# A two-layer GRU with a mixture of experts: the state update as one scan from a ring in PSUM, the output scaling moved to VectorE

## The diff under test

With n - h from the tanh and the old state side by side, the new state is n + z * (h - n), one scan of three entries per element: n, then the factor -1 with the old state, then the factor z with n. The tanh is written twice, before and behind the old state, into a ring of eight states in a PSUM bank. The second sigmoid and the product of z and the old state are gone, and so are their signs and the factor on the state. The scaling by the gain is done by VectorE for four steps in one instruction. The bank of `p_misc` now holds the ring, so the output projection moves to `p_rz`, and the logits and the transposed tile to other columns of the bank that the down product writes. Parts of the conditioning are done some slots earlier.

```diff
@@ -60,6 +59,10 @@
 assert LAG == GROUP + 1
 PAD = (SPAN + 1) * B
 
+RING = 8
+STATE = 56
+PAD_LEFT = 4
+
 
 V_BIN, V_BGATE, V_BOUT, V_LNG, V_LNB, V_CB1, V_B1, V_CB2 = 0, 1, 2, 3, 4, 5, 6, 10
...
@@ -119,14 +122,9 @@
     return (s - 1) // SPAN % 2, (s - 1) % SPAN
 
 
-def by_gate(weights):
-    return weights[:, :, :].rearrange("p k (g d) -> p k g d", g=3)
-
-
-def misc_before(c):
-
-
-    return CHUNKS + (3 * c - 4 if c > 1 else 0) if isinstance(c, int) else c * 3 + (CHUNKS + 2 - 6)
+def state_slot(s):
+
+    return PAD_LEFT + STATE * ((s + 2) % RING)
 
 
...
@@ -143,10 +141,10 @@
 
 
 
-COND_PE = {-1: (0, 1), **{s: (2 * s - 14, 2 * s - 13) for s in range(8, 16)}, 17: (18,),
-           18: (19,), 20: (20, 21), 21: (22,), 22: (23,), 24: (24, 25), 25: (26, 27)}
-COND_DVE = {-1: (0, 1, 2), 16: (3,), 18: (4,), 22: (5,), 23: (6,), 26: (7, 8)}
-COND_POOL = 19
+COND_PE = {-1: (0, 1), **{s: (2 * s - 10, 2 * s - 9) for s in range(6, 14)}, 15: (18,),
+           16: (19,), 18: (20, 21), 19: (22, 23), 20: (24, 25), 21: (26, 27)}
+COND_DVE = {-1: (0, 1, 2), 14: (3,), 16: (4,), 19: (5,), 20: (6,), 21: (7, 8)}
+COND_POOL = 17
 
 
...
@@ -302,11 +295,12 @@
         n_at = p_n[:, :, 0:48 * SPAN].rearrange("p k (t l b a) -> p k t l b a", l=2, b=B, a=3)
         PRE = 48 * SPAN
         p_gu = ctx.enter_context(nc.psum_tensor("p_gu", [D, 2, 512], F32))
-        p_ym = ctx.enter_context(nc.psum_tensor("p_ym", [D, 2, 512], F32))
-        p_gate, p_up, p_y, p_misc = p_gu[:, 0, :], p_gu[:, 1, :], p_ym[:, 0, :], p_ym[:, 1, :]
-        mix_banks = [p_misc, p_up]
+        p_ys = ctx.enter_context(nc.psum_tensor("p_ys", [D, 2, 512], F32))
+        p_gate, p_up, p_y, state = p_gu[:, 0, :], p_gu[:, 1, :], p_ys[:, 0, :], p_ys[:, 1, :]
+        p_o, p_logits, p_turned = p_rz[:, 1, 256:256 + TOK], p_y[:, 128:128 + E], p_y[:, 256:256 + D]
+        mix_banks = [p_y, p_up]
         y_banks = p_rz[:, :, :].rearrange("p k (b t) -> p (k b) t", t=T)
-        ffn1_banks = [p_gu, p_n, p_ym, p_rz]
+        ffn1_banks = [p_gu, p_n, p_ys, p_rz]
         ffn2_banks = [p_rz[:, 0, :], p_rz[:, 1, :], p_n[:, 0, :], p_n[:, 1, :]]
 
...
@@ -536,6 +533,10 @@
                         pe.wait_ge(gate_read, CHUNKS * E)
                     elif blocks[0] == 0:
                         wait_count(pe, acc_ready, j)
+                        if s in (START, START + 6) and is_chunk(c - 1):
+                            pe.wait_ge(logits_taken, c)
+                        if s == START + 6 and is_chunk(c - 2):
+                            pe.wait_ge(turned_taken, c - 1)
                     if blocks[0] == 0:
                         pe.wait_ge(hidden_hi_ready, j + 1)
                         if in_drain(chunk, e):
@@ -544,8 +545,6 @@
                             pe.wait_ge(hidden_lo_pool, j + 1)
                         if isinstance(chunk, int) and chunk == 0:
                             pe.wait_ge(down_lo_ready, e + 1)
-                            if e == 0:
-                                pe.wait_ge(c_dve, 16)
                     for f in blocks:
                         at = slice(f * D, (f + 1) * D)
...
@@ -612,28 +611,30 @@
                 if is_chunk(c) and s % SPAN == SPAN - 2:
                     if isinstance(c, int) and s == SPAN - 2:
                         pe.wait_ge(mix_ready, 2 if c == 0 else CHUNKS)
+                    if s == START and is_chunk(c - 1):
+                        pe.wait_ge(o_taken, c)
                     input0(c, s + 3, SPAN)
                 if isinstance(c, int) and c == 0:
                     if s == 1:
                         pe.wait_ge(got["x"], 16)
                     if s == 2:
                         pe.wait_ge(got["proj"], 16)
-                        pe.matmul(p_y[:, 0:B], w_gate, condT, start=True, stop=True).then_inc(gate_done, 1)
+                        pe.matmul(p_gate[:, 0:B], w_gate, condT, start=True, stop=True).then_inc(gate_done, 1)
                     if 1 <= s < CHUNKS:
                         mixed(s)
                 if s == LAG and is_chunk(c - 1):
-                    pe.wait_ge(gated_ready, c * STEPS)
-                    pe.wait_ge(misc_taken, misc_before(c))
-                    pe.matmul(p_misc[:, 0:TOK], w_out, gated[:, :, :].rearrange("p t b -> p (t b)"),
+                    pe.wait_ge(gated_ready, c * (STEPS // GROUP))
+                    pe.matmul(p_o, w_out, gated[:, :, :].rearrange("p t b -> p (t b)"),
                               start=True, stop=True).then_inc(o_projected, 1)
                 if s == START and is_chunk(c - 1):
-                    pe.wait_ge(misc_taken, misc_before(c) + 1)
-                    pe.matmul(p_misc[:, 0:E], oT[:, :], w_router, start=True, stop=True)\
+                    pe.wait_ge(o_taken, c)
+                    if is_chunk(c - 2):
+                        pe.wait_ge(acc_ready, (c - 2) * E + 5)
+                    pe.matmul(p_logits, oT[:, :], w_router, start=True, stop=True)\
                         .then_inc(logits_ready, 1)
                 if s == START + 6 and is_chunk(c - 2):
                     pe.wait_ge(acc_ready, (c - 1) * E)
-                    pe.wait_ge(misc_taken, misc_before(c) + (2 if is_chunk(c - 1) else 0))
-                    pe.transpose(p_misc[:, 0:D], acc[:, 1, :], ident[:, :]).then_inc(x1_transposed, 1)
+                    pe.transpose(p_turned, acc[:, 1, :], ident[:, :]).then_inc(x1_transposed, 1)
                 if expert_of(c, s)[2] == 0:
                     expert_products(0, c, s)
...
@@ -725,30 +726,26 @@
                 act.wait_ge(rz_ready, k + 1)
                 act.activation(factors[:, :, l0:l1, 2:24:3], rz_at[:, bank_no, at, :, l0:l1, :],
                                ACT.Sigmoid, scale=GRU_UNSCALE).then_inc(gates_ready, 1)
-                wait_count(act, kept_ready, k)
-                act.activation(z_gate[:, l0:l1, :], rz_at[:, bank_no, at, Z_, l0:l1, :],
-                               ACT.Sigmoid, scale=-GRU_UNSCALE).then_inc(z_ready, 1)
                 act.wait_ge(pre_ready, k + 1)
-                act.activation(addends[:, l0:l1, 0:24:3],
-                               p_n[:, bank_no, PRE + 24 * l0 + 2:PRE + 24 * l1:3], ACT.Tanh,
+                old = state_slot(s)
+                act.activation(state[:, old + 24 * l0:old + 24 * l1].rearrange("p (i k) -> p i k", k=3)[:, :, 0:3:2],
+                               p_n[:, bank_no, PRE + 24 * l0:PRE + 24 * l1].rearrange("p (i k) -> p i k", k=3)
+                               [:, :, 2:3].to_broadcast([D, B * (l1 - l0), 2]), ACT.Tanh,
                                scale=GRU_UNSCALE).then_inc(cand_ready, 1)
 
             def mixed(k):
-                act.wait_ge(misc_written, k + 1)
+                act.wait_ge(mix_written, k + 1)
...
+                act.activation(mix_hi[:, k * TOK:(k + 1) * TOK], mix[:, k % 2, :], ACT.Copy)\
+                    .then_inc(mix_hi_ready, 1)
 
             def split_weights(layer_no):
 
-                for gates, sign in ((slice(0, 3, 2), 1.0), (slice(1, 2), -1.0)):
-                    last = act.activation(by_gate(gru_hi[layer_no])[:, :, gates, :],
-                                          by_gate(gru_f[layer_no])[:, :, gates, :], ACT.Copy,
-                                          scale=sign * W_SCALE)
-                last.then_inc(split_hi, 1)
+                act.activation(gru_hi[layer_no][:, :, :], gru_f[layer_no][:, :, :], ACT.Copy,
+                               scale=W_SCALE).then_inc(split_hi, 1)
 
             def split_expert(piece):
...
@@ -793,9 +790,8 @@
                     if not (isinstance(c, int) and c == 1):
                         act.wait_ge(logits_ready, c - 1)
                         act.wait_ge(o_lo_ready, c - 1)
-                    act.activation(oT[:, :], p_misc[:, 0:TOK], ACT.Identity, bias=vec(V_BOUT))\
-                        .then_inc(misc_taken, 1)
-                    act.wait_ge(misc_taken, misc_before(c) + 1)
+                    act.activation(oT[:, :], p_o, ACT.Identity, bias=vec(V_BOUT)).then_inc(o_taken, 1)
+                    act.wait_ge(o_taken, c)
                     act.activation(o_hi[:, bass.ds((c - 1) * TOK, TOK)], oT[:, :], ACT.Copy, scale=O_SCALE)\
                         .then_inc(o_hi_ready, 1)
                 if s == START + 2 and is_chunk(c - 1):
@@ -807,8 +803,8 @@
                 out_of_gate(c, s)
                 if s == START + 6 and is_chunk(c - 2):
                     act.wait_ge(x1_transposed, c - 1)
-                    act.activation(x1T[:, bass.ds((c - 2) * TOK, TOK)], p_misc[:, 0:TOK], ACT.Copy)\
-                        .then_inc(misc_taken, 1)
+                    act.activation(x1T[:, bass.ds((c - 2) * TOK, TOK)], p_turned, ACT.Copy)\
+                        .then_inc(turned_taken, 1)
                 if isinstance(c, int) and c < 2:
                     if c == 0 and 2 <= s <= CHUNKS:
...
@@ -884,41 +880,48 @@
                 dve.tensor_tensor_scan(p_n[:, bank_no, PRE + 24 * l0:PRE + 24 * l1], flat(factors[:, 0, :, :]),
```

(62 more changed lines are left out.)

## The program it belongs to

```python
mixed = tanh(einsum('bte,he->bth', x, W_in) + b_in + ctx)
def step(h, xt):                     # both GRU layers, 128 steps
    hg = h @ Whh.T + bhh
    xr, xz, xn = split(xt, 3); hr, hz, hn = split(hg, 3)
    r = sigmoid(xr + hr); z = sigmoid(xz + hz)
    n = tanh(xn + r * hn)
    return (1.0 - z) * n + z * h
gated = gate[:, None, :] * h2 + h2
o = einsum('bth,eh->bte', gated, W_out) + b_out
weights = top-2 of softmax(o @ W_router.T), renormalised
for wg, wu, wd, wt in experts:       # 8 of them, all computed
    acc = acc + wt * ((silu(o @ wg.T) * (o @ wu.T)) @ wd.T)
x = x + acc
layer = base[None] + einsum('bdr,bkr->bdk', x_a, x_b)   # from cond
y = x + einsum('btc,bco->bto', x, layer)
x = x + qlinear(gelu(qlinear(y, w1, b1)), w2, b2)       # int8-like rounding
```

## Baseline

| | before |
|---|---|
| median of 3 runs | 363.6 us (362.53 to 365.3) |
| the profiled execution's span | 362.6 us |
| PE busy | 307.2 us (85%) |
| DVE busy | 288.3 us (79%) |
| ACT busy | 200.1 us (55%) |
| POOL busy | 196.9 us (54%) |
| z times old state, L888, DVE | 133 times, 436 ns each |
| sigmoid of -z, L729, ACT, from 120 to 300 us | 84 times, 178 ns each |
| tanh, L732, ACT | 133 times, 192 ns each |
| scaling of the output, L1287, POOL | 128 times, 204 ns each |

### One profiled run, no edit

The page is one execution under the profiler, slowest core; times in us unless marked ns, Lnnn a source line. Parts: engine busy times, 40 slices in busy tenths (PEclk is TensorE's granted clock), DMA queues, the critical chain, the costliest instruction groups (busy, mean ns, idle before and its releaser), DMA issues.

```text
span 362.6 us, 14164 instructions
## 1 busy us (share of the span) xinstructions
PE 307.2 (85%) x5242; PEld 261.1 (72%) x5242; DVE 288.3 (79%) x994; ACT 200.1 (55%) x694; POOL 196.9 (54%) x295
## 2 busy tenths in 40 slices
PE   2898779989989998998999899989989971588993
PEld 1787628888879887887888798878879761587322
DVE  6578894788997898889889878998999880486466
ACT  5475443556655666665666556656656661253442
POOL 5013553576666766776676666667667750350013
PEclk9999999999998999999999989999999997599667
DMA  6992000000000000000000000000000000000001
GB/s 189 420 407 107 2 3 1 2 2 5 2 5 2 0 0 0 0 0 0 0 0 0 0 0 0 0 0 0 0 0 0 3 3 1 0 2 2 0 0 60
DMA packets 3219, 11.02 MB, mean 30 GB/s; under 512 B 364, under 2 KB 1268, under 8 KB 2936
## 3 DMA queue, kind: packets, MB, share of 16 engines
q1 hardware_dynamic: 3192, 10.66, 7.7%
HBM read 10.13 MB, written 0.52 MB: 29 GB/s over the span
## 4 chain that ended last, share of the span: by engine, by line
POOL 36%; issue 32%; PE 17%; DVE 10%; ACT 2%; POOLq 1%; DMA 1%; SPq 0%; DVEq 0%; ACTq 0%
POOL silu L1264 18%; POOL hidden_lo L1255 15%; POOL gated L1287 3%; DVE parts L894 2%; PE p_n L603 2%; PE p_rz L480 2%; PE p_gu L524 2%; PE p_ym L587 1%; DVE p_n L884 1%; PE p_rz L487 1%; DVE ffn_q L1220 1%; DVE addends L888 1%; DMA gru_f<-gru 1%; PE p_rz L595 1%; ACT factors L726 1%
## 5 line engine op out<-in xcount | busy, mean ns | idle before, releaser
L524 PE MATMUL p_gu<-o_hi,gu_hi 128*128 (+1 forms) x512 | 98.8, 228 | 15.0 <-DVE hidden L945 14.8
L524 PE MATMUL p_gu<-o_hi,gu_lo 128*128 (+1 forms) x512 | 98.4, 228 | 0.0
L524 PE MATMUL p_gu<-o_lo,gu_hi 128*128 (+1 forms) x512 | 98.3, 228 | 0.0
L1264 POOL TENSOR_TENSOR silu<-gate_c,sig 128x512 f32<-128x512 f32 x63 | 80.6, 1280 | 17.9 <-ACT gate_c L775 8.6
L1287 POOL TENSOR_TENSOR gated<-state,gain 128x8 f32<-128x8 f32 x128 | 26.1, 204 | 106.9 <-DVE state L898 106.9
L524 PEld LDWEIGHTS p_gu<-o_hi,gu_hi 128*128 128x128 f16 x512 | 52.9, 103 | 19.4 <-DVE hidden L945 16.1
L480 PE MATMUL p_rz<-parts,gru_hi 128*128 128x8 f16 x512 | 46.8, 171 | 23.3 <-DVE parts L894 22.7
L480 PEld LDWEIGHTS p_rz<-parts,gru_hi 128*128 128x128 f16 x512 | 36.0, 98 | 39.5 <-DVE parts L894 33.2
L1255 POOL TENSOR_TENSOR hidden_lo<-hidden,hidden_hi 128x512 f16<-128x512 f32 x55 | 63.7, 1158 | 0.0
L726 ACT ACTIVATE factors<-p_rz 128x32 f32<-128x32 f32 (+1 forms) x133 | 28.3, 212 | 58.0 <-PE p_rz L487 55.8
L888 DVE TENSOR_TENSOR addends<-z_gate,state 128x16 f32<-128x16 f32 (+1 forms) x133 | 58.0, 436 | 0.0
(11 more groups left out here) (221 smaller groups left out, 908.9 us busy)
## 6 DMA issues: line engine op xcount, KB each, us to landing
gu_f<-gate_up SPq DMA_DIRECT2D x8, 512.0 KB, 14.1
down_f<-down SPq DMA_DIRECT2D x1, 2048.0 KB, 16.3
c_w<-cond_w SPq DMA_DIRECT2D x1, 1024.0 KB, 7.6
gru_f<-gru SPq DMA_DIRECT2D x2, 384.0 KB, 4.5
ffn_sb<-ffn SPq DMA_DIRECT2D x1, 576.0 KB, 10.2
x_tok<-x_tok SPq DMA_DIRECT2D x1, 512.0 KB, 19.4
out<-down_f SPq DMA_DIRECT2D x4, 128.0 KB, 2.0
xT_sb<-xT SPq DMA_DIRECT2D x1, 448.0 KB, 5.0
```

The lines of the kernel that those rows point to most:

```text
L524: last = pe.matmul(bank_[:, f * D:(f + 1) * D], (gu_hi, gu_lo, gu_hi)[product][:, e, w], (x_hi, x_hi, x_lo)[product], start=product == 0, ...
L1264: pool.tensor_tensor(silu[:, e % 2, :], gate_c[:, e % 2, :], sig[:, e % 2, :], ALU.mult)\
```

## On the chip

Faster: a run takes 3.3% less time than it did.

| | before | after |
|---|---|---|
| median | 363.87 us (362.53 to 365.3, 4 runs) | 352.12 us (349.49 to 355.32, 4 runs) |
| ratio | 1 | 0.9665, 95% interval 0.9618 to 0.9713 |
| the profiled execution's span | 362.6 us | 353.6 us |
| PE busy | 307.2 us | 296.8 us |
| DVE busy | 288.3 us | 247.7 us |

The kernel became 3.3% faster, about 12 us. The profiled execution of the changed kernel was a slow one of its four (355.32 us), so its whole span is not compared closely; the stretches inside the recurrence are. In places the granted clock falls to 0.50 for about 3.4 us, with two such stretches in the steady chunks of either trace.

The account below looks back on a forecast made before the run. It took the two GRU layers' recurrence to set the pace in the steady stage. 13 us gained against 14 to 15 lost, with 3 us of waits overlapping with later slack, gave 362 us, range 352 to 371.

Parts of the forecast that it names:

- The product held up by GpSimd: VectorE's z times old state, 0.17 us alone, 0.56 beside GpSimd; removing it gains 10 us over some 105 steps.
- routing and start: Routing operations queued behind, and a shorter start, may bring 3 us more.
- The larger tanh and scans in PSUM: Tanh writes twice as many elements and scans work in PSUM: 0.02 us lost a step, 2 to 3 us.
- The scaling on VectorE: Scaling every fourth step ahead of the `hidden` product, where VectorE is full: about 0.15 us lost 32 times, 5 us.
- The bank wait: Down product waits for ScalarE to copy the transposed tile out of their shared bank: 1 us in seven chunks, 7 us.
- slack: Some of the waits should overlap with later slack, taken as 3 us back.
- the PSUM place: Scans working in PSUM, counted with the larger tanh at 0.02 us lost a step; 0.05 in the slower case.

## Looking back

### Why the prediction was wrong

It forecast 362 us, nearly no change, and gave a gain of over 1% a chance of 0.38; the changed kernel took 352.12 us, at the very end of the stated range (352 to 371).

**The main cause.** The gain comes from VectorE's short path in every step, from the start of the first scan (`r * hn + xn`) to the start of the hi scan (the new state's high part): over 133 steps it fell from 92.2 to 68.7 us, 23.5 us. The product of z and the old state was held up beside GpSimd, and the hi scan waited for it. A wait for a PSUM bank, described below, took 12.0 us of the gain back. With that wait taken out as well the kernel took 340.17 us, 24.1 below the 364.26 us that the kernel before took beside it, and the whole recurrence was 23.9 us shorter in the trace: what the path gained reached the time of the launch. With a product of the same shape, read by nobody, and VectorE's wait for it put back into the changed kernel it took 364.28 us, ratio to the kernel before 1.001: those two alone cost as much as the change gained. On the path they bring back 16.9 of the 23.5 us. With the product alone, no wait, it took 356.41 us.

**The product held up by GpSimd: right, and about the right size.** The prediction read that the product takes 0.17 us alone and up to 0.56 beside GpSimd, and put 10 us on it and 3 on routing and start. In the changed kernel's path, what is left of the 23.5 us once the 0.08 us of the idle steps (below) is taken out 133 times is 13. In the trace of the kernel before, the product ends 0.02 to 0.05 us after GpSimd's running operation. Reading z from PSUM in the kernel before, with every instruction kept, brought the product from 465 to 169 ns (from 120 to 280 us) and the path to 0.58 us in contended and idle steps alike, and took 14.3 us off its sum. The kernel gained only 4.5 us from the medians, since the other stretch of the step, from the hi scan to the next first scan, took 8.6 us back. Of that, 2.8 us are the hold itself, passed on: beside `silu` the hi scan, whose inputs both lay in SBUF there, took 0.73 us instead of 0.26 once in each of the six steady chunks. Another 3.4 us stand where the granted clock fell to 0.50: a stretch of 2.06 us there against 1.24.

**The larger tanh and scans in PSUM: the step that failed.** The prediction counted 0.02 us of loss a step, 2 to 3 us, and nothing for the semaphore of the removed product. The path fell to 0.50 us where it had been 0.58 with nothing contending: 0.08 us in 133 steps, 10.6 us gained. Two runs split it. With the ring in SBUF the path was 0.515 us, so PSUM gives about 0.015 of it (the tanh of 32 elements took 181 ns into PSUM and 196 into SBUF). The Trainium skill, page "ScalarE: Activation LUTs", section "Step-by-step: what each stage is for", says that ScalarE writes PSUM faster than SBUF; the two means agree. With the unread product and VectorE's wait for it the path was 0.56 to 0.57 us, with the product and no wait 0.50 to 0.52, so the wait costs 0.05 to 0.07 us. It shows between the tanh's end and the hi scan's start: 0.10 us in the three kernels with that wait, 0.03 in the five without it. The prediction had taken the product for free wherever it lay under the tanh; the product was hidden there, its wait was not. The second sigmoid, which went too, did not sit on this path: the tanh starts 0.28 to 0.29 us behind the first scan's start with it and without it.

**The scaling on VectorE: counted 5 us, cost little or nothing that shows.** The prediction argued that VectorE is full between the hi scan and the next first scan in those slots. It is, but the stretch had a hole: without the scaling `hidden` started 0.26 us after the subtraction, with it 0.19. The stretch of the slots with scaling stayed at 1.34, 1.24 and 1.32 us (slots 0, 4, 8), from 1.345, 1.25 and 1.32. In the fourth of them, slot 12, it was 1.31 us once the bank wait was out, from 1.25. The scaling was not moved by itself in any run.

**The bank wait: right, but too small.** The prediction put the down product's wait for ScalarE's copy of the transposed tile at 1 us in seven chunks, 7 us, and then let slack take 3 us back. With the tile in a place of its own the kernel took 340.17 us, 12.0 us less, and the stretch in that slot fell from 2.68 to 1.31 us. The copy ended 1.0 us after the old start of the down product; the prediction left out that the product starts 0.21 us after the copy's end, and no slack came back: TensorE stood for 1.16 us each time. The six such slots of the recurrence make 8.2 us. Another 2.5 us of the changed kernel's trace lie in the slots right behind two of them, where the granted clock fell to 0.50 for 3.4 us, and it did not fall in the trace with the tile in its own place. That the bank wait brings this on is not shown: the traces of three kernels that keep the wait and have the product back have no such stretch in their steady chunks, and the kernel before, without the wait, has two.

**The ring's place matters most for what it prevents.** With the ring in SBUF and all else as changed, the kernel took 368.92 us, ratio 1.0143 to the kernel before. Its scans then had all operands in SBUF and were held behind GpSimd too: in the slot with the router's logits one of 0.23 us took 1.20 and ended 0.12 us after `hidden_lo`. The prediction treated the PSUM place as a cost alone. The medians are 16.8 us apart; the traces show 14.3 us more in the recurrence: 6.6 in six such slots, 5.5 in the second chunk, where one hi scan took 3.35 us, and 1.7 on the path to the hi scan. Where the rest lies is not shown.

**The move of the scaling off GpSimd** has no gain of its own that the times show. A small product per step put back on GpSimd, beside the unread one on VectorE, gave 357.74 us against 356.41, with intervals of the ratios that overlap (0.9748 to 0.9891, 0.9721 to 0.9883). On the path it did lengthen the hold, from 0.56 to 0.65 us in four of sixteen slots and by 2.2 us in sum. That may be part of the 6.6 us of the path that product and wait did not bring back; no run has all three.

The terms as measured: 23.5 us gained on the path (about 10.6 everywhere and 13 where GpSimd held it), 12.0 lost to the bank wait, half-clock stretches included. That is 11.5 us, against 11.75 between the medians. The first figure comes from one trace of each kernel and the second from medians of launches, so the closeness of the two is in part luck. Against the prediction's sum, the failed step moved it by 13 us and the scaling by 5 towards faster, and the bank wait by 8 towards slower.

### What to carry to other kernels

Read the gap in front of each operation of a recurrence, not only the operations: an operation that is hidden under another engine's may still cost through its semaphore, here 0.05 to 0.07 us in every step. When VectorE's small operations show lengths that vary, lay their ends beside GpSimd's; an operand in PSUM took them out of its reach here, but where the next operation still had all its inputs in SBUF, that one was held instead. And when a transient moves into a bank that another product uses, look for who must empty it before that product, and in what order that engine's list does it.

### What the runs showed of the hardware

A VectorE scan of 128x48 with all operands in SBUF is held up by GpSimd as a product is (1.20 us instead of 0.23 with the ring in SBUF, 0.73 instead of 0.26 in the kernel before with z in PSUM), while in the changed kernel the scans that read PSUM all took at most 0.26 us. The hold ends 0.02 to 0.05 us after GpSimd's operation for a product and up to 0.12 us after it for a scan. The scaling of four steps at once took 189 ns with the ring in SBUF and was never held; in the steps read it started while GpSimd was idle (at 120.61 us, `hidden_lo` at 120.81), so that run does not say whether it could be.

A wait of VectorE for its own earlier product, already over or about to be, delayed the next scan by 0.05 to 0.07 us when a wait for ScalarE stood behind it: the scan started 0.10 us after the tanh's end instead of 0.03. Whether the order of the two waits or their number makes it was not tried.
